# Wide attention: both score halves of the next tile ahead of the turn, exponentials in two buffers a head, turned copies between the maxima

## The chip, the cores and the metric

The kernel runs on all 8 cores of one Trainium2 chip. The metric is the device time of the slowest core in microseconds (us), as the median of several executions. Every core computes the layers described here; the span of each core is listed by the profile, and the page of the profile is that of the slowest one.

## The reference

The program is a chain of eight residual layers (four attentions, each followed by a feed-forward layer) on an input of 2 x 1024 tokens of width 128. The change touches only the attention of the second pair, with 8 heads of width 64, over all 1024 tokens of each of the two sequences and without a mask:

```python
    def _L1_attn_ref(x, W_qk, b_qk, W_v, b_v, W_out, b_out, ln_gamma, ln_beta):
        ...
        B, S, D_IN = (2, 512, 128)
        H, D_HEAD = (8, 64)
        ...
        qk = x @ W_qk + b_qk
        qk = qk.reshape(b, s, H, D_HEAD, 2)
        q, k = (qk[..., 0], qk[..., 1])
        v = (x @ W_v + b_v).reshape(b, s, H, D_HEAD)
        sim = jnp.einsum('bihd,bjhd->bhij', q, k) * scale
        attn = jax.nn.softmax(sim, axis=-1)
        o = jnp.einsum('bhij,bjhd->bihd', attn, v)
        o = o.reshape(b, s, V_DIM)
        y = _layernorm(o @ W_out + b_out, ln_gamma, ln_beta)
        return (y + x) * RSQRT2
```

The input drawn for this case has 2 sequences of 1024 tokens in place of the shape that stands in the first quoted line.

## The kernel before

The layer is the function `wide_attention`. Queries, keys and values are projected first; queries and keys are kept as a high and a low part, so that scores come from three products. The work is then cut into 32 tiles. A tile `T` is 128 queries (one `t` of eight) of one pair of heads of one sequence; the two heads of the pair are `h` = 0 and 1. Four tiles of one pair form a group (`qtile` = 4), whose number the code calls `half`; there are 8 groups.

For each tile the engines do this, and semaphores order them; nothing is scheduled by a planner, and each engine's order is the order in which its block is written:

- TensorE, `scores(T, half)` (L1035): queries by keys, for 512 of the 1024 keys (`half` = 0 or 1) and both heads, six multiplies. It waits until an exponential of the tile before has freed the banks.
- VectorE, `maxima(T, h)` (L1263): the negated maximum of 128 x 1024 scores of head h.
- ScalarE, `exponentials(T, h)` (L1177): the exponentials with that maximum as bias, into the buffer `wide_e` of the head, and their sums; an instruction that reads the accumulator follows.
- TensorE, `turn(T, h)` (L1053): 16 transposes of the exponentials into the banks 5 and 6.
- VectorE and ScalarE, `copy_turned(T, h)` (L1268 and L1182): each copies one of these two banks into `wide_et`. The next turn waits for both.
- TensorE, `attend(last_half, k)` (L1071): values of the group before by its turned exponentials, two of eight steps `k` with each tile, accumulated in bank 7. After the eighth, in the fourth tile of a group, ScalarE's `copy_u` (L1186) copies the result to `wide_u`.
- TensorE, `out_proj(last_half - 1, h)` (L1085): the output projection of the group before that one, one call for each head, in the first tile of a group from tile 8 on. It writes bank 7 too, so ScalarE's `copy_out` (L1192) has to copy the first head's result out before the second call starts, and the second's before the values' next group starts. GpSimd scales and adds the copies later.

The loop of TensorE runs scores, turn, scores, values, turn. The last group has functions of its own (`attend_last`, `out_last`), which use banks that the scores no longer need.

## Time and profile before

| What | Value |
|---|---|
| Median of 3 runs | 937.41 us (934.77 to 937.66) |
| Profiled execution, device time | 942.42 us |
| Its span, slowest core (core 4) | 940.6 us |
| Spans of the 8 cores | 923.8 to 940.6 us |
| Mean granted clock of the cores | 0.835 to 0.850 of full speed |
| TensorE, share of the span | 77% |
| VectorE | 66% |
| ScalarE | 51% |
| GpSimd | 12% |

The span runs from the first to the last instruction of the core and lies 1.8 us below the time of the same execution. Busy shares are means over all eight layers. PE is TensorE, PEld its weight loads, DVE VectorE, ACT ScalarE, POOL GpSimd. The granted clock is the share of TensorE's full 2.4 GHz. In a timeline neighbouring instructions of one line are merged (x2 is two of them), and square brackets tell the idle time of that engine just before and what ended it.

### The profile page before, as it was taken

The page shows a single profiled execution, that of the slowest core. Times are in us where ns is not written, and L with a number is a line of the kernel's source. Part 1 is how long each engine was busy: PE and PEld are TensorE (multiplying, and loading weights), DVE is VectorE, ACT ScalarE, POOL GpSimd, SP SyncE. Part 2 cuts the span into 40 slices and gives each one's busy share as a digit, 9 for nine tenths or more (in the row PEclk, how much of TensorE's full clock was granted, in tenths as well). Part 3 has the DMA queues.
Part 4 walks back from the last instruction along what each step waited for, and adds up shares of the span by engine and source line. Part 5 has one row for each costly group of instructions (what it writes and reads, how often), then busy time and mean ns, then how long its engine had stood idle before and what let it go on. Part 6 is the DMA issues. An engine that isn't in the chain of part 4 may idle for free. (4 is left out here: it accounts for less than half of the span.)

```text
span 940.6 us, 18057 instructions; the slowest of 8 cores (923.8 to 940.6 us)
## 1 busy us (share of the span) xinstructions
PE 720.8 (77%) x7182; PEld 448.2 (48%) x7188; DVE 619.0 (66%) x1275; ACT 479.1 (51%) x879; POOL 110.9 (12%) x164
## 2 busy tenths in 40 slices
PE   5746577799999972999762589899997856757858
PEld 2623534555555542788640134454443544622438
DVE  4879664566666656798853898777882137248637
ACT  3455353566666632232261289787888613132642
POOL 0000010011111100322020010201102003000013
PEclk9857688699999995699975599999999966577979
DMA  2000010000000004000047100000000002036000
GB/s 66 1 1 1 22 42 1 2 1 1 1 2 2 1 1 145 1 1 1 9 136 183 36 1 1 2 3 2 3 2 2 3 14 80 20 110 193 2 2 7
DMA packets 21009, 25.95 MB, mean 28 GB/s; under 512 B 3243, under 2 KB 16573, under 8 KB 20798
## 3 DMA queue, kind: packets, MB, share of 16 engines
q1 hardware_dynamic: 20926, 24.79, 9.2%
q8 instruction: 58, 0.95, 0.4%
q14 instruction: 25, 0.20, 0.1%
HBM read 18.76 MB, written 5.24 MB: 26 GB/s over the span
## 5 line engine op out<-in xcount | busy, mean ns | idle before, releaser
L2858 DVE TENSOR_REDUCE blm_tops<-psum 128x16 f32<-128x1024 f32 x128 | 150.5, 1218 | 29.5 <-PE psum L2551 29.0
L2708 ACT ACTIVATE blm_e<-psum 128x512 f32<-128x512 f32 x256 | 136.2, 618 | 6.6 <-PE psum L2575 4.9
L1177 ACT ACTIVATE wide_e<-psum,wide_minus_top 128x1024 f32<-128x1024 f32 x64 | 71.7, 1120 | 58.3 <-DVE wide_minus_top L1263 58.3
L1263 DVE TENSOR_REDUCE wide_minus_top<-psum 128x1 f32<-128x1024 f32 x64 | 75.4, 1220 | 23.2 <-PE psum L1035 23.2
L1268 DVE COPY wide_et<-psum 128x512 f32<-128x512 f32 x64 | 44.2, 691 | 46.5 <-PE psum L1053 46.5
L2551 PE MATMUL psum<-blk_k_stack,blk_q_stack 64*128 64x512 bf16 x256 | 55.1, 427 | 25.3 <-DMA blk_k_stack<-rows_blk 12.9
L2590 PE MATMUL psum<-blm_e,blk_v 128*32 128x256 f32 x1024 | 70.8, 395 | 0.3 <-ACT blm_e L2708 0.3
L2575 PE MATMUL psum<-blk_q_stack,blk_k_stack 64*128 64x256 bf16 x512 | 56.7, 285 | 16.8 <-ACT blk_ut L2727 11.1
L1053 PEld LDWEIGHTS psum<-identity,wide_e 64*128 64x128 f32 x1024 | 42.8, 147 | 32.0 <-issue 29.8
L1071 PE MATMUL psum<-wide_et,wide_v 128*64 128x512 f32 x224 | 55.3, 614 | 0.4
L273 PE MATMUL psum<-identity,x_norm 128*128 128x128 f32 x50 | 14.8, 449 | 51.4 <-DVE x_norm L208 51.4
L453 ACT ACTIVATE moe_gated<-psum,moe_w 128x512 f32<-128x512 f32 x34 | 23.4, 689 | 57.3 <-PE psum L54 57.3
L46 POOL TENSOR_TENSOR moe_w_part<-moe_w,moe_w_part 128x256 fp32r<-128x256 f32 x33 | 23.9, 728 | 220.9 <-DVE moe_w_part L41 220.9
L1053 PE MATMUL psum<-identity,wide_e 64*128 64x64 f32 x1024 | 49.5, 237 | 0.2
L2575 PEld LDWEIGHTS psum<-blk_q_stack,blk_k_stack 64*128 64x128 bf16 x512 | 19.3, 96 | 63.6 <-ACT blm_e L2708 33.1
L1035 PE MATMUL psum<-wide_k_high,wide_q_high 64*128 64x512 f32 x128 | 36.1, 527 | 14.9 <-ACT wide_e L1177 11.2
L414 PE MATMUL psum<-moe_w,moe_prod 128*128 128x128 f32 x336 | 46.5, 280 | 0.7 <-issue 0.4
L414 PEld LDWEIGHTS psum<-moe_w,moe_prod 128*128 128x128 f32 x336 | 45.1, 196 | 3.7 <-issue 1.0
L52 PE MATMUL psum<-moe_x_part,moe_w_part 128*128 128x512 f32 (+1 forms) x100 | 42.6, 426 | 4.6 <-DVE moe_w_part L41 4.3
L2727 ACT COPY blk_ut<-psum 128x512 f32<-128x512 f32 x64 | 38.7, 605 | 13.4 <-PE psum L2590 12.8
L1182 ACT COPY wide_et<-psum 128x512 f32<-128x512 f32 x64 | 37.6, 588 | 10.3 <-PE psum L1053 9.5
L2590 PEld LDWEIGHTS psum<-blm_e,blk_v 128*32 128x32 f32 x1024 | 27.2, 111 | 29.0 <-ACT blm_e L2708 12.0
(400 smaller groups left out, 1496.2 us busy)
## 6 DMA issues: line engine op xcount, KB each, us to landing
moe_w<-in_l1f_weights_dram SPq DMA_DIRECT2D x4, 774.0 KB, 8.9
moe_w<-in_l3f_weights_dram SPq DMA_DIRECT2D x4, 768.0 KB, 7.8
rows_blk<-blk_ut SPq DMA_DIRECT2D x4, 384.0 KB, 3.0
blk_l2a_consts<-in_l2a_consts_dram SPq DMA_DIRECT2D x1, 1089.0 KB, 5.0
rows_blk<-blk_ut SPq DMA_DIRECT2D x4, 256.0 KB, 3.2
blk_q_stack<-rows_blk SPq DMA_DIRECT2D x8, 128.0 KB, 2.8
blk_k_stack<-rows_blk SPq DMA_DIRECT2D x8, 128.0 KB, 2.8
rot_k_stack<-rows_rot SPq DMA_DIRECT2D x8, 128.0 KB, 2.9
```

The lines of the kernel that those rows point to most:

```text
L52: pe.matmul(out, left_high, right_high, start=True, stop=False)
L414: mm = pe.matmul(y_ps[n % 2][:, j * P:(j + 1) * P], prod[n % (lag + 1)][:, j * P:(j + 1) * P], w[:, e, 2 * P:3 * P], start=True, stop=True)
L1053: mm = pe.transpose(turn_ps[j][:, k * dh:(k + 1) * dh], e[h][rows, k // TPC ^ swap, at:at + P], c.ident[rows, dh * j:dh * j + dh])
L1071: mm = pe.matmul(u_ps[dh * h:dh * h + dh, :], v[:, b * TPB + k, at:at + dh], et[half % 2][:, h, k, :], start=(k == 0), stop=(k == TPB - 1))
L1177: act.activation(e[h][:, :, :], score_ps(T, h), ACT.Exp, bias=minus_top[:, T, h:h + 1], accum_out=l[:, T, h:h + 1]).then_inc(exp_ready, 1)
L1263: dve.tensor_reduce(minus_top[:, T, h:h + 1], score_ps(T, h), AX.XY, ALU.max, negate=True).then_inc(top_ready, 1)
L1268: dve.tensor_copy(turned_to(T, h, 0), by_key_tile(turn_ps[0])).then_inc(et_dve, 1)
L2551: mm = pe.matmul(out[:, h, :], q_stack[rows_of(h), gp, t * P:(t + 1) * P], k_stack[rows_of(h), gp, lo:lo + BANK], start=True, stop=True)
L2575: mm = pe.matmul(out[h][:, at:at + 2 * P], k_stack[rows_of(h), gp, keys], q_stack[rows_of(h), gp, q], start=True, stop=inside)
L2590: mm = pe.matmul(av_ps[32 * j:32 * j + 32, h * 2 * P:(h + 1) * 2 * P], v_window(n, 2 * p + h, 4 * half + j), e[(16 * n + part) % 3][:, h, ...
L2708: act.activation(out, shared("exp", n, x, h), ACT.Exp, scale=SCALE).then_inc(exp_done, 1)
L2858: dve.tensor_reduce(tops[n % 2][:, 2 * p:2 * p + 2, t, lo // BLK:(lo + BANK) // BLK], src.rearrange("p h (b j) -> p h b j", j=BLK), AX.X, ...
```

## The change

On TensorE the second half of the next tile's scores moves ahead of the turn of head 0, so that both halves stand together. The exponentials of odd and even tiles go to different buffers, and an exponential waits for the turn two tiles back and not for the last one. ScalarE copies both output projections ahead of the first turn, and the turn of head 1 behind both exponentials. VectorE copies the turn of head 0 between the two maxima.

```diff
-        e = [sb(f"e{h}", [P, 2, BANK]) for h in range(2)]
+        e = [[sb(f"e{k}{h}", [P, 2, BANK]) for h in range(2)] for k in range(2)]
...
                 if k == 0:
                     out_proj(last_half - 1, 0)
-                turn(T, 0)
+                if T + 1 < tiles:
+                    scores(T + 1, 1)
                 if k == 0:
                     out_proj(last_half - 1, 1)
-                if T + 1 < tiles:
-                    scores(T + 1, 1)
+                turn(T, 0)
                 attend(last_half, k)
                 attend(last_half, k + 1)
                 turn(T, 1)
...
             def exponentials(T, h):
                 act.wait_ge(top_ready, 2 * T + h + 1)
-                if T:
-                    act.wait_ge(turned, 2 * (T - 1) + h + 1)
-                act.activation(e[h][:, :, :], score_ps(T, h), ACT.Exp, bias=minus_top[:, T, h:h + 1],
+                if T >= 2:
+                    act.wait_ge(turned, 2 * (T - 2) + h + 1)
+                act.activation(e[T % 2][h][:, :, :], score_ps(T, h), ACT.Exp, bias=minus_top[:, T, h:h + 1],
                                accum_out=l[:, T, h:h + 1]).then_inc(exp_ready, 1)
...
                 if projects:
                     copy_out(T // qtile - 2, 0)
+                    copy_out(T // qtile - 2, 1)
                 copy_turned(T, 0)
-                if projects:
-                    copy_out(T // qtile - 2, 1)
                 if T + 1 < tiles:
                     exponentials(T + 1, 0)
                 if T % qtile == qtile - 1 and T >= qtile:
                     copy_u(T // qtile - 1)
-                copy_turned(T, 1)
                 if T + 1 < tiles:
                     exponentials(T + 1, 1)
+                copy_turned(T, 1)
...
             for T in range(tiles):
+                if T + 1 < tiles:
+                    maxima(T + 1, 0)
                 copy_turned(T, 0)
                 if T + 1 < tiles:
-                    for h in range(2):
-                        maxima(T + 1, h)
+                    maxima(T + 1, 1)
                 copy_turned(T, 1)
```

`turn` reads `e[T % 2][h]` accordingly. One line fewer stands in ScalarE's loop, so that VectorE's lines carry numbers lower by one after the change.

TensorE's order in a plain tile from the second group on; L1035 is `scores`, L1053 `turn`, L1071 `attend`, and the semaphores waited for stand in brackets. The rows with a minus are the order before, those with a plus the new one.

```order
-L1053 MATMUL psum<-identity,wide_e 128x64 [waits wide_et_dve,wide_et_act,wide_exp]
-L1053 MATMUL psum<-identity,wide_e 128x64 x15
-L1035 MATMUL psum<-wide_k_high,wide_q_high 128x512 [waits wide_exp]
-L1035 MATMUL psum<-wide_k_high,wide_q_high 128x512
-L1035 MATMUL psum<-wide_k_high,wide_q_low 128x512 x2
-L1035 MATMUL psum<-wide_k_low,wide_q_high 128x512 x2
+L1035 MATMUL psum<-wide_k_high,wide_q_high 128x512 [waits wide_exp]
+L1035 MATMUL psum<-wide_k_high,wide_q_high 128x512
+L1035 MATMUL psum<-wide_k_high,wide_q_low 128x512 x2
+L1035 MATMUL psum<-wide_k_low,wide_q_high 128x512 x2
+L1053 MATMUL psum<-identity,wide_e 128x64 [waits wide_et_dve,wide_et_act,wide_exp]
+L1053 MATMUL psum<-identity,wide_e 128x64 x15
```

The turn of head 0, 16 transposes, has moved behind the six multiplies of the second half of scores, and directly ahead of the values.

ScalarE's order at the end of a group and in the first tile of the next, before; L1177 is an exponential, L1186 `copy_u`, L1182 `copy_turned`, L1192 `copy_out`.

```order
L1177 ACTIVATE wide_e,wide_l<-psum,wide_minus_top 128x1024 [waits wide_turned,wide_top]
L1186 COPY wide_u<-psum 128x512 [waits wide_av]
L1182 COPY wide_et<-psum 128x8x64 [waits wide_turned]
L1177 ACTIVATE wide_e,wide_l<-psum,wide_minus_top 128x1024 [waits wide_turned,wide_top]
L1192 COPY wide_outs<-psum 128x512 [waits wide_out]
L1182 COPY wide_et<-psum 128x8x64 [waits wide_turned]
L1192 COPY wide_outs<-psum 128x512 [waits wide_out]
L1177 ACTIVATE wide_e,wide_l<-psum,wide_minus_top 128x1024 [waits wide_turned,wide_top]
```

The same place after the change:

```order
L1186 COPY wide_u<-psum 128x512 [waits wide_av]
L1177 ACTIVATE wide_e,wide_l<-psum,wide_minus_top 128x1024 [waits wide_turned,wide_top]
L1182 COPY wide_et<-psum 128x8x64 [waits wide_turned]
L1192 COPY wide_outs<-psum 128x512 [waits wide_summed,wide_out] x2
L1182 COPY wide_et<-psum 128x8x64 [waits wide_turned]
L1177 ACTIVATE wide_e,wide_l<-psum,wide_minus_top 128x1024 [waits wide_turned,wide_top] x2
```

Only the exponential of head 1 now stands between the copy of the values' output and the copy of the turn of head 1, and both copies of projections stand together ahead of the next copy of a turn.

VectorE's order over a tile and a half, before; L1263 is a maximum, L1268 `copy_turned`.

```order
L1263 TENSOR_REDUCE wide_minus_top<-psum 128x1 [waits wide_scored]
L1263 TENSOR_REDUCE wide_minus_top<-psum 128x1
L1268 COPY wide_et<-psum 128x8x64 [waits wide_turned] x2
L1263 TENSOR_REDUCE wide_minus_top<-psum 128x1 [waits wide_scored]
L1263 TENSOR_REDUCE wide_minus_top<-psum 128x1
```

And after the change, with the line numbers lower by one:

```order
L1267 COPY wide_et<-psum 128x8x64 [waits wide_turned]
L1262 TENSOR_REDUCE wide_minus_top<-psum 128x1
L1267 COPY wide_et<-psum 128x8x64 [waits wide_turned]
L1262 TENSOR_REDUCE wide_minus_top<-psum 128x1 [waits wide_scored]
L1267 COPY wide_et<-psum 128x8x64 [waits wide_turned]
L1262 TENSOR_REDUCE wide_minus_top<-psum 128x1
```

A maximum and a copy now alternate: the copy of head 0's turn lies between the two maxima of the next tile.

## Rows read from the trace of the kernel before

**Rows 1.** The page, head and section 1: busy time, share of the span, instructions.
```profile
span 940.6 us, 18057 instructions; the slowest of 8 cores (923.8 to 940.6 us)
PE 720.8 (77%) x7182; PEld 448.2 (48%) x7188; DVE 619.0 (66%) x1275; ACT 479.1 (51%) x879; POOL 110.9 (12%) x164
```

**Rows 2.** The page, section 5: groups by line; busy, mean ns, idle before.
```profile
L1177 ACT ACTIVATE wide_e<-psum,wide_minus_top 128x1024 f32<-128x1024 f32 x64 | 71.7, 1120 | 58.3 <-DVE wide_minus_top L1263 58.3
L1268 DVE COPY wide_et<-psum 128x512 f32<-128x512 f32 x64 | 44.2, 691 | 46.5 <-PE psum L1053 46.5
```

**Rows 3.** Timeline, one plain tile: start us, us, engine, line, operation.
```profile
303.09 2.35 DVE L1263 TENSOR_REDUCE wide_minus_top<-psum 128x1 f32<-128x1024 f32 x2 [0.47 <-PE psum L1035]
...
304.35 1.11 ACT L1177 ACTIVATE wide_e<-psum,wide_minus_top 128x1024 f32<-128x1024 f32 x1 [1.84 <-DVE wide_minus_top L1263]
...
305.60 0.59 ACT L1182 COPY wide_et<-psum 128x512 f32<-128x512 f32 x1
...
305.61 0.50 PE L1035 MATMUL psum<-wide_k_high,wide_q_high 64*128 64x512 f32 x2
...
306.08 1.12 ACT L1177 ACTIVATE wide_e<-psum,wide_minus_top 128x1024 f32<-128x1024 f32 x1
...
306.44 0.71 PE L1053 MATMUL psum<-identity,wide_e 64*128 64x64 f32 x16
...
307.35 0.50 PE L1035 MATMUL psum<-wide_k_high,wide_q_high 64*128 64x512 f32 x2 [0.20 <-ACT wide_e L1177]
...
308.35 1.23 DVE L1263 TENSOR_REDUCE wide_minus_top<-psum 128x1 f32<-128x1024 f32 x1 [0.47 <-PE psum L1035]
```

**Rows 4.** Stretches of the stage: length, busy time by engine, granted clock (PEclk).
```profile
157.20:163.30 6.10, 4.03 (x48) 3.16 (x46) 3.65 (x5) 3.38 (x6) 0.00 (x0) 0.74 0.00 0
169.10:175.50 6.40, 4.69 (x50) 3.72 (x48) 3.62 (x4) 3.38 (x6) 0.00 (x0) 0.50 0.01 3
205.84:228.80 22.96, 21.84 (x224) 12.50 (x224) 15.07 (x18) 14.96 (x27) 4.56 (x5) 1.00 0.01 1
```

**Rows 5.** Timeline of VectorE around a group's first tile.
```profile
313.62 2.36 DVE L1263 TENSOR_REDUCE wide_minus_top<-psum 128x1 f32<-128x1024 f32 x2 [0.47 <-PE psum L1035]
...
320.64 2.36 DVE L1263 TENSOR_REDUCE wide_minus_top<-psum 128x1 f32<-128x1024 f32 x2 [1.43 <-PE psum L1035]
...
326.04 1.23 DVE L1263 TENSOR_REDUCE wide_minus_top<-psum 128x1 f32<-128x1024 f32 x1 [0.47 <-PE psum L1035]
```

**Rows 6.** Timeline, other engines in the same group's first tile.
```profile
315.99 0.58 ACT L1186 COPY wide_u<-psum 128x512 f32<-128x512 f32 x1
...
316.94 0.83 PE L1085 MATMUL psum<-wide_l1a_w_out,wide_u 64*128 64x128 f32 x6
...
318.03 0.60 ACT L1192 COPY wide_outs<-psum 128x512 f32<-128x512 f32 x1
```

**Rows 7.** Timeline, an early tile at the lower clock.
```profile
169.07 2.36 DVE L1263 TENSOR_REDUCE wide_minus_top<-psum 128x1 f32<-128x1024 f32 x2 [0.96 <-PE psum L1035]
...
171.35 0.68 DVE L1268 COPY wide_et<-psum 128x512 f32<-128x512 f32 x1
...
171.59 0.80 PE L1035 MATMUL psum<-wide_k_high,wide_q_high 64*128 64x512 f32 x2 [1.71 <-ACT wide_e L1177]
...
173.03 1.06 PE L1053 MATMUL psum<-identity,wide_e 64*128 64x64 f32 x16
...
173.85 0.78 PE L1035 MATMUL psum<-wide_k_high,wide_q_high 64*128 64x512 f32 x2
...
175.52 1.23 DVE L1263 TENSOR_REDUCE wide_minus_top<-psum 128x1 f32<-128x1024 f32 x1 [0.69 <-PE psum L1035]
```

**Rows 8.** Timeline of TensorE after the last scores.
```profile
335.59 0.71 PE L1053 MATMUL psum<-identity,wide_e 64*128 64x64 f32 x16
...
336.23 1.94 PE L1071 MATMUL psum<-wide_et,wide_v 128*64 128x512 f32 x8
...
338.10 0.71 PE L1053 MATMUL psum<-identity,wide_e 64*128 64x64 f32 x16
```

More of the change, by code:

```diff
@@ L1052, in turn @@
                         rows = slice(dh * j, dh * j + dh)
-                        mm = pe.transpose(turn_ps[j][:, k * dh:(k + 1) * dh], e[h][rows, k // TPC ^ swap, at:at + P],
+                        mm = pe.transpose(turn_ps[j][:, k * dh:(k + 1) * dh], e[T % 2][h][rows, k // TPC ^ swap, at:at + P],
                                           c.ident[rows, dh * j:dh * j + dh])
```

## The prediction

> **What bounds the kernel now.** I read the views in this order: the page's head, its costliest groups, the timeline of one plain tile, the stretches by granted clock, and the timelines around a group's first tile, of an early tile and of the stage's end. The page's head gives the span of the profiled execution, 940.6 us, and TensorE as the busiest engine over the whole program [rows 1]; that share covers eight layers and says nothing about this stage. The costliest groups show two engines of wide attention that stand idle by turns: ScalarE waits 58.3 us in front of the exponentials, all of it for VectorE's maxima, and VectorE waits 46.5 us in front of its copies of turned exponentials, for TensorE [rows 2]. So the stage is a loop of dependences through three engines. It has 32 tiles, and I count a tile's period from its maxima to the maxima of the next.
>
> In a plain tile the reader can add up the loop [rows 3]. From the start of the maximum of head 0 to the start of its exponential is 1.26 us (303.09 to 304.35). From there to the exponential of head 1 is 1.73 (306.08); ScalarE's copy of the tile before (from 305.60) lies between. From that exponential's start to the second half of scores is 1.27 (307.35), from there to the next maximum 1.00 (308.35). The sum is 5.26 us, the period. Neither the second maximum nor VectorE's copy is in it. TensorE isn't the limit either: scores to turn takes 0.83 start to start (305.61 to 306.44), turn to values 0.64 (335.59 to 336.23), values to turn 1.87 (to 338.10) [rows 3, 8]. Two score halves, two turns and one stretch of values make 2 x 0.83 + 2 x 0.64 + 1.87 = 4.81 us of the 5.26.
>
> Two kinds of tile differ. The first of each group of four, from tile 8 on, takes 7.02 us (313.62 to 320.64) and the one after it 5.40 (to 326.04) [rows 5]: the copy of the values' output (315.99, 0.58 us) delays the second exponential, and the second half of scores waits behind the second output projection, which waits for the copy out of the first (318.03, 0.60 us) [rows 6]. It repeats six times; a group of four takes 22.96 us at a granted clock of 1.00, 2.4 GHz [rows 4]. The first tiles run at 0.74 and then 0.50 [rows 4]; at 0.50, 1.2 GHz, the period is 6.45 us (169.07 to 175.52) [rows 7], because TensorE must end the first half of scores (1.44 to the turn at 173.03) and that turn (0.82, to 173.85) before the second half starts.
>
> **The change, part by part.** No instruction is added or removed; what changes is order and buffers.
>
> *The two buffers.* They drop a wait of the exponential for the turn of the tile before. Today's idle time in front of L1177 ends with the maxima in all of its 58.3 us [rows 2], so the wait was never the last one and dropping it gives 0 in the old order. In the new one, worked out below, the second turn of a tile ends at 3.05 and the exponential that would need its buffer could start at 3.01: one buffer would cost 0.1 us a tile, two keep it at 0.
>
> *A plain tile, new order.* I set the start of the maximum of head 0 to 0. The turn of head 0 now stands behind the second half of scores, which started at -1.00, so it starts at -0.17 and ends 0.71 later, at 0.54. The maximum holds VectorE for 1.14 (two and the step to the copy take 169.07 to 171.35, so 2.28 for two) [rows 7]; the copy starts at 1.14 and takes 0.69 less the 0.08 by which neighbours on VectorE overlap, 0.61; the second maximum starts at 1.75, its exponential at 1.75 + 1.26 = 3.01, the second half of scores at 3.01 + 1.27 = 4.28, and the next maximum at 5.28. TensorE: values at 0.47, second turn at 2.34, first half of the next scores at 2.98 (its exponential started at 1.26 and lets it go at 2.52), free at 3.81, so 0.47 us early. The loop has traded ScalarE's copy and the first exponential for VectorE's copy and the second maximum: 5.28 against 5.26. Some 20 plain tiles at 0.02 are **+0.4 us**. Where the copy would find its turn late (later than 1.14), the stall would pass into the second maximum at once; today it has 0.6 us of cover.
>
> *The group's first tile.* In the tile before it, the copy of the values' output moves between the two exponentials. Values end at 0.47 + 1.94 = 2.41, the copy takes 0.58 to about 3.03, and the exponential of head 1 can't start before 3.01 anyway: hidden, the cover being the second maximum. Without that cover it costs its 0.58. The first output projection follows the first half of scores at 3.81 and takes some 0.9 us (six of its eight passes are seen in 0.83) [rows 6]. I let the second half of scores start at 4.45 instead of 4.28, so the maximum comes at 5.45. ScalarE's copy out starts when the projection is done, 4.8, and ends at 5.4; the second projection runs from 5.5 to 6.4, the second copy out to 7.0. The turn of head 0 is now queued behind both on TensorE, and VectorE's and ScalarE's copies wait for it: it ends at about 6.9, VectorE's copy starts at 6.95, the second maximum at 7.55, its exponential at 8.8, the scores at 10.1. TensorE itself is slower: values at 7.0 (they wait for the copy out), turn at 8.9, first half at 9.5, second half not before 10.3, and the next maximum at 11.3. Before, the same two periods took 12.42 (313.62 to 326.04) [rows 5]. That is 1.1 us each, six times: **-6.6 us**. The bounds come from the projection's durations. With both at the 0.71 that the turn takes for its burst of short multiplies [rows 8] the same steps give 11.0 for the pair, -8.5 in all; if the projections and the scores next to them slow each other by 0.3 more, 11.6, -4.9.
>
> *The early tiles.* At 0.50 the new loop has the same 4.28 up to the second half of scores, then 1.67 (173.85 to 175.52) [rows 7]: 5.95 against 6.45. TensorE's first half is done in time: second turn at 1.87, first half at 2.69, free at 4.13. Two tiles at 0.50 give 0.5 each; two at a mixed clock (0.74 in the first) [rows 4] I put at 0.3. The very first pair of scores no longer waits for the turn between its halves, 0.82 at most [rows 7], I take 0.6. Sum **-2.2 us**, between -1.5 (all at 1.2 GHz) and -5.6 (below).
>
> *The end.* Behind the last scores TensorE is the limit, values and turns following each other without a gap [rows 8]. One turn that was done ahead of those scores is now behind them: **+0.6 us** (its 0.64). ScalarE's copy for tile 30 ends at about 4.8, where TensorE reaches the turn of tile 31 anyway; if it is late, add up to 0.3.
>
> Sum: -6.6 - 2.2 + 0.4 + 0.6 = -7.8 us. The profiled execution took 942.42 us (1.8 around its span), so 934.6 for one like it; it lies 5.0 us above the median of the runs, 937.41. The stage's periods depend on no other core and on no transfer, so I take the difference over: 937.4 - 7.8 = **929.6 us**. What follows the stage begins when it ends and moves with it.
>
> **The rivals.**
>
> *The clock rises earlier.* Today TensorE stands idle for 1.71 us in front of the first half of scores of an early tile [rows 7]; in the new order the second turn lies there and the gaps are shorter. If tiles 1 to 4 then run at 2.4 GHz they take 4 x 5.28 = 21.1 instead of some 25.1 us (two of about 6.1, two of 6.45), and with 0.6 at the start and 1.0 in the fifth the early part gives 5.6 instead of 2.2: 926.2 us. For it: 0.74 was granted in tiles with scores and turns alone [rows 4]. Against it: the same work at the same share kept it at 0.50 in the next [rows 4]. The Trainium skill, TensorE: Matmul & The Clock Gate, Part 4 (PE-mode transpose), says that the higher clock does not engage for transposes. By that rule these tiles, with many turns in them, would stay low until the values join, and the early part would give 1.5 and not 2.2; the 0.74 speaks against it and the 0.50 doesn't, and nothing in my sum hangs on it. 14 in 100.
>
> *The gain at the group's first tile doesn't come.* Projections, turn and values now stand in one line on TensorE and the second maximum waits for the turn through VectorE's copy. If the pair of periods stays at 12.4, only -2.2 + 1.0 is left: 936.2 us, no difference that can be measured. For it: TensorE needs 2 x 4.81 plus two projections, some 11.3, close to what I claim. Against it: nothing in the new line waits for the second exponential any more. 9 in 100.
>
> *Slower: the turn comes late in every tile.* The ScalarE copy of the second turn now stands behind the second exponential. That ends at 4.27, the copy at about 4.8, and the next tile's first turn wants to start at 5.11 on TensorE. The slack is 0.3 us, and another 0.6 lies between the turn's end and the copy that VectorE puts between the maxima. Should the two be used up and a tile be late by more than 7.8 / 25 = 0.3 us, the kernel is slower; at 0.5 us a tile it ends at 937.4 - 7.8 + 12.5 = 942.1 us. The rows speak against it with 0.9 us of slack together [rows 3]. 6 in 100.
>
> **How the numbers follow.** The forecast itself has 66 in 100, the rivals 14, 9 and 6, and 5 are left for something between -3 and -5 us or just under the limit. A measurement of this kernel tells about 0.3% (2.8 us) from no change. Faster: 66 + 14 + 4 = 84; within: 9 + 1 = 10; slower: 6. The forecast's own bounds are 937.4 - 8.5 - 2.2 + 1.0 = 927.7 and 937.4 - 4.9 - 1.5 + 1.3 = 932.3; with the clock's rival the low end is 937.4 - 8.5 - 5.6 + 1.0 = 924.3. Towards the second rival I go to 934.5, which leaves out about 2 in 10.
>
> **What would show it.** In the new profile VectorE alternates maximum and copy without idle time between them, plain tiles have a period of 5.2 to 5.4 us, a group of four takes about 21.9 us instead of 22.96, copy of the values' output lies wholly in front of the second exponential, and the stretch from the last maxima to the end of the stage is 0.6 us longer. ScalarE's idle time in front of the exponentials (1.84 us a tile in rows 3) falls to some 0.6, as its copy of the first turn now lies there, and some 1.0 appears in front of that copy. I am wrong if a plain tile's copy on VectorE shows idle time ahead of it, if the first tile of a group and its successor together take over 12 us, or if the granted clock falls below 1.00 after the values have joined.

## The result and the profile after

The changed kernel takes 927.87 us (median of 20 runs, the profiled execution 925.86), the kernel before on the same chip 938.07 us; the ratio is 0.9884, with an interval of 0.9866 to 0.9901, some 10.9 us. The prediction said 929.6, a gain of 7.8 us. Where cores of one die showed a lower granted clock than the rest, a run is left out of the ratios, and below such cores are left out too. Page of the changed kernel: the head, and from section 5 the lines that answer to [rows 1] and [rows 2], with those of the maxima and of ScalarE's copies of turns.

```profile
span 924.1 us, 18055 instructions; the slowest of 8 cores (913.2 to 924.1 us)
...
L1262 DVE TENSOR_REDUCE wide_minus_top<-psum 128x1 f32<-128x1024 f32 x64 | 78.0, 1220 | 45.3 <-PE psum L1035 45.3
L1177 ACT ACTIVATE wide_e<-psum,wide_minus_top 128x1024 f32<-128x1024 f32 x64 | 71.5, 1116 | 18.7 <-DVE wide_minus_top L1262 18.5
...
L1182 ACT COPY wide_et<-psum 128x512 f32<-128x512 f32 x64 | 37.2, 582 | 31.4 <-PE psum L1053 31.4
...
L1267 DVE COPY wide_et<-psum 128x512 f32<-128x512 f32 x64 | 43.9, 687 | 13.9 <-PE psum L1053 12.8
```

The last two kinds in the kernel before, the maxima and ScalarE's copies of turns:

```profile
L1263 DVE TENSOR_REDUCE wide_minus_top<-psum 128x1 f32<-128x1024 f32 x64 | 75.4, 1220 | 23.2 <-PE psum L1035 23.2
L1182 ACT COPY wide_et<-psum 128x512 f32<-128x512 f32 x64 | 37.6, 588 | 10.3 <-PE psum L1053 9.5
```

The reader sees that waits have mostly moved. ScalarE stands idle for 18.7 us in front of the exponentials instead of 58.3, and VectorE for 13.9 in front of its copies instead of 46.5; but ScalarE now waits 31.4 us for turns instead of 10.3, and VectorE 45.3 for scores instead of 23.2. The busy times are nearly as before. Where the time was gained can't be read from these sums. It shows in where each tile's loop closes. One plain tile, core 0, in order of time; columns as in [rows 3].

```profile
185.52 1.23 DVE L1262 TENSOR_REDUCE wide_minus_top<-psum 128x1 f32<-128x1024 f32 x1 [1.55 <-PE psum L1035]
...
186.01 0.59 ACT L1182 COPY wide_et<-psum 128x512 f32<-128x512 f32 x1 [1.07 <-PE psum L1053]
...
186.66 0.68 DVE L1267 COPY wide_et<-psum 128x512 f32<-128x512 f32 x1
...
186.78 1.11 ACT L1177 ACTIVATE wide_e<-psum,wide_minus_top 128x1024 f32<-128x1024 f32 x1 [0.18 <-DVE wide_minus_top L1262]
...
187.26 1.22 DVE L1262 TENSOR_REDUCE wide_minus_top<-psum 128x1 f32<-128x1024 f32 x1
...
188.29 0.47 PE L1035 MATMUL psum<-wide_k_high,wide_q_high 64*128 64x512 f32 x2
188.50 1.11 ACT L1177 ACTIVATE wide_e<-psum,wide_minus_top 128x1024 f32<-128x1024 f32 x1 [0.52 <-DVE wide_minus_top L1262]
...
190.77 1.22 DVE L1262 TENSOR_REDUCE wide_minus_top<-psum 128x1 f32<-128x1024 f32 x1 [1.55 <-PE psum L1035]
```

VectorE does maximum, copy, maximum with no idle time between. The second maximum starts 1.74 after the first (1.75 worked out), the second exponential 1.24 later, the next maximum at 5.25 (5.28 worked out). ScalarE's idle time in front of the two exponentials is 0.18 + 0.52 = 0.70 (some 0.6 foreseen), and 1.07 stands in front of its copy of the turn (some 1.0 foreseen).

The same core, the group's end and its first tile. L1186 copies the values' output, L1085 is a projection, L1192 its copy.

```profile
193.13 0.59 ACT L1186 COPY wide_u<-psum 128x512 f32<-128x512 f32 x1
...
193.76 1.12 ACT L1177 ACTIVATE wide_e<-psum,wide_minus_top 128x1024 f32<-128x1024 f32 x1
...
196.11 1.22 DVE L1262 TENSOR_REDUCE wide_minus_top<-psum 128x1 f32<-128x1024 f32 x1 [1.53 <-PE psum L1035]
...
197.80 0.69 DVE L1267 COPY wide_et<-psum 128x512 f32<-128x512 f32 x1 [0.47 <-PE psum L1053]
...
198.03 1.94 PE L1071 MATMUL psum<-wide_et,wide_v 128*64 128x512 f32 x8 [0.27 <-ACT wide_outs L1192]
...
202.10 1.23 DVE L1262 TENSOR_REDUCE wide_minus_top<-psum 128x1 f32<-128x1024 f32 x1 [0.75 <-PE psum L1035]
```

The pair that took 12.42 us in [rows 5] now takes 5.34 and 5.99, from 190.77 over 196.11 to 202.10, so 11.33 (11.3 forecast). The copy at 193.13 is over before the exponential at 193.76 starts.

A word on names. [rows 5] number a period by its maxima, so the 7.02 there and the 5.34 here are the same period, from tile 8's maxima to tile 9's (and likewise in every later group), and so are the 5.40 and the 5.99. In the sections below a period is named by the loop iteration whose copies lie in it: the first of the pair is the group's last tile, the second the group's first tile. The sum of the pair doesn't depend on the names.

The group of four beginning there, core 0, columns as in [rows 4]:

```profile
196.11:217.94 21.83, 20.42 (x224) 12.47 (x225) 14.78 (x17) 15.34 (x27) 4.56 (x4) 1.00 0.01 2
```

It takes 21.83 us instead of 22.96 at the same clock of 1.00, so 1.13 us less; over six groups that is 6.8 us. The stage's end, core 0: the last tile's first maximum, and VectorE's last instruction of the stage.

```profile
316.53 1.22 DVE L1262 TENSOR_REDUCE wide_minus_top<-psum 128x1 f32<-128x1024 f32 x1 [1.56 <-PE psum L1035]
...
333.67 1.13 DVE L1304 SCALAR_TENSOR_TENSOR x_norm_t<-psum,wide_rl,x_norm_t 128x128 f32<-128x128 f32 x4 [1.94 <-PE psum L1110]
```

From 316.53 to 334.80 is 18.27 us.

For the kernels below I took the same three stretches from VectorE's timeline of each core of the profiled execution: from tile 0's first maximum to tile 6's (T0 to T6), on to tile 31's, and on to the end of that last instruction. Means over the undisturbed cores, in us. The first two rows and the result come from one chip, `one_buffer` to `scores_ahead` from a second, `before_fed` and `changed_fed` from a third, and `changed_again`, `group_only`, `mixed` and `mixed_fed` from a fourth. Every ratio below is to the kernel before on the same chip; that kernel's trace is from the first only.

| kernel | T0 to T6 | T6 to T31 | T31 to end | sum |
|---|---|---|---|---|
| before | 44.4 | 143.0 | 17.8 | 205.2 |
| changed | 40.3 | 136.3 | 18.3 | 194.8 |
| changed_again | 41.4 | 136.3 | 18.3 | 195.9 |
| one_buffer | 42.0 | 142.6 | 18.3 | 203.0 |
| vector_old | 47.5 | 153.6 | 17.7 | 218.8 |
| maxima_first | 44.5 | 141.7 | 19.1 | 205.3 |
| scores_ahead | 41.6 | 133.9 | 19.4 | 194.9 |
| group_only | 44.1 | 141.6 | 17.8 | 203.5 |
| before_fed | 39.8 | 143.0 | 17.8 | 200.6 |
| changed_fed | 40.3 | 136.3 | 18.3 | 194.8 |
| mixed | 41.7 | 133.6 | 18.6 | 193.9 |
| mixed_fed | 38.7 | 133.6 | 18.6 | 190.9 |

The middle stretch is the same on every core within some 0.1 us and from execution to execution; the first varies by core (before 42.9 to 45.9, changed 39.3 to 42.1). The stage accounts for 10.4 us: 4.1 in the early tiles, 6.7 in the middle, and 0.5 lost at the end. That is close to the 10.9 of the ratio, but it isn't the same measure: the cores' spans in the two profiles differ by 13.5 us on average, and the other 3.1 lie outside the stage, where one core differs from another by up to 14 us in a single profile.

The first stretch has two parts that behave differently: up to tile 1's maximum, and the five tiles from there (T1 to T6). Up to tile 1 a core takes one of two times, a short one where a clock of 1.00 was granted in all of it, and one 1.4 to 1.8 us longer where its mean was 0.86 to 0.89:

| kernel | short | long | cores with the short | T1 to T6, mean | granted clock in it |
|---|---|---|---|---|---|
| before | 13.3 | 14.8 | 2 of 8 | 29.99 | 0.67 to 0.82 |
| changed | 12.7 to 12.8 | 14.2, 14.5 | 6 of 8 | 27.13 | 0.76 to 0.94 |
| group_only (early tiles in the old order) | 13.3 | 14.8 to 15.1 | 3 of 8 | 29.82 | 0.67 to 0.82 |
| changed_again | 12.8 | 14.1 to 14.5 | 2 of 8 | 27.45 | 0.81 to 0.94 |
| before_fed | 13.3 | 14.8 | 7 of 8 | 26.33 | 1.00 |
| changed_fed | 12.7 | 14.2 to 14.5 | 1 of 6 | 26.25 | 1.00 |

How many cores get the short time doesn't follow the order: 6 and 2 of 8 in two executions of the changed kernel, 2 and 7 of 8 in the kernel before and in `before_fed`, which does the same up to there. So some 0.7 of the 4.1 us of the early tiles is luck of these two profiles; like compared with like, the new order is worth 0.3 to 0.6 us there.

### The profile page after: what moved, and what is told of

Read it like the earlier page. It is cut to its first block and busy times, and to the rows that moved or that the text cites. A ratio compares the mean times of both kernels' runs of the same rounds, so it can differ in the third digit from the quotient of the medians.

```text
span 924.1 us, 18055 instructions; the slowest of 8 cores (913.2 to 924.1 us)
## 1 busy us (share of the span) xinstructions
PE 703.0 (76%) x7182; PEld 441.1 (48%) x7188; DVE 616.1 (67%) x1275; ACT 482.0 (52%) x879; POOL 110.8 (12%) x164
## 3 DMA queue, kind: packets, MB, share of 16 engines
HBM read 18.76 MB, written 5.24 MB: 26 GB/s over the span
## 5 line engine op out<-in xcount | busy, mean ns | idle before, releaser
L1262 DVE TENSOR_REDUCE wide_minus_top<-psum 128x1 f32<-128x1024 f32 x64 | 78.0, 1220 | 45.3 <-PE psum L1035 45.3
L1177 ACT ACTIVATE wide_e<-psum,wide_minus_top 128x1024 f32<-128x1024 f32 x64 | 71.5, 1116 | 18.7 <-DVE wide_minus_top L1262 18.5
L1053 PEld LDWEIGHTS psum<-identity,wide_e 64*128 64x128 f32 x1024 | 41.6, 140 | 32.9 <-issue 24.7
L1071 PE MATMUL psum<-wide_et,wide_v 128*64 128x512 f32 x224 | 54.2, 604 | 1.6 <-ACT wide_outs L1192 1.6
L1182 ACT COPY wide_et<-psum 128x512 f32<-128x512 f32 x64 | 37.2, 582 | 31.4 <-PE psum L1053 31.4
L1267 DVE COPY wide_et<-psum 128x512 f32<-128x512 f32 x64 | 43.9, 687 | 13.9 <-PE psum L1053 12.8
L273 PE MATMUL psum<-identity,x_norm 128*128 128x128 f32 x50 | 14.8, 449 | 50.5 <-DVE x_norm L208 50.5
L1053 PE MATMUL psum<-identity,wide_e 64*128 64x64 f32 x1024 | 46.9, 228 | 6.1 <-DVE wide_et L1267 6.1
L2727 ACT COPY blk_ut<-psum 128x512 f32<-128x512 f32 x64 | 38.7, 605 | 13.6 <-PE psum L2590 13.1
L52 PE MATMUL psum<-moe_x_part,moe_w_part 128*128 128x512 f32 (+1 forms) x100 | 42.1, 421 | 4.5 <-DVE moe_w_part L41 4.2
L1035 PE MATMUL psum<-wide_k_high,wide_q_high 64*128 64x512 f32 x128 | 31.7, 481 | 12.2 <-ACT wide_e L1177 9.7
```

The lines of the kernel that those rows point to most:

```text
L52: pe.matmul(out, left_high, right_high, start=True, stop=False)
L1053: mm = pe.transpose(turn_ps[j][:, k * dh:(k + 1) * dh], e[T % 2][h][rows, k // TPC ^ swap, at:at + P], c.ident[rows, dh * j:dh * j + dh])
L1071: mm = pe.matmul(u_ps[dh * h:dh * h + dh, :], v[:, b * TPB + k, at:at + dh], et[half % 2][:, h, k, :], start=(k == 0), stop=(k == TPB - 1))
L1177: act.activation(e[T % 2][h][:, :, :], score_ps(T, h), ACT.Exp, bias=minus_top[:, T, h:h + 1], accum_out=l[:, T, h:h + 1]).then_inc(exp_re ...
L1262: dve.tensor_reduce(minus_top[:, T, h:h + 1], score_ps(T, h), AX.XY, ALU.max, negate=True).then_inc(top_ready, 1)
L1267: dve.tensor_copy(turned_to(T, h, 0), by_key_tile(turn_ps[0])).then_inc(et_dve, 1)
```

## The experiments

Each edit is against the changed kernel unless said otherwise.

**One buffer of exponentials a head, new order.** Does the buffering matter, or only the order?

```diff
-                if T >= 2:
-                    act.wait_ge(turned, 2 * (T - 2) + h + 1)
-                act.activation(e[T % 2][h][:, :, :], score_ps(T, h), ...
+                if T:
+                    act.wait_ge(turned, 2 * (T - 1) + h + 1)
+                act.activation(e[h][:, :, :], score_ps(T, h), ...
```

> The new orders on all engines, but one buffer of exponentials a head, as before the change. My account: in a plain tile the turn of head 1 ends just as the second exponential starts (177.98 and 178.01 us in the profile of the changed kernel), so plain tiles keep their 5.25 us to within 0.05. After a group's first tile the second exponential (199.66) runs ahead of that turn (ends 200.61), and with one buffer it waits about 1.0 us, of which 0.7 reach the scores, since TensorE starts them only at 201.21. Six such places: 4 us, with the plain tiles' 0 to 1 some 4 to 5 us over the changed kernel, 932 to 933 us. Rival: the buffers are worth nothing and the order is everything: 928 us. Second rival: the overlap of the buffers is the gain and without them the kernel is back at 937 us.

Measured: ratio 0.9965 (0.9940 to 0.9989) against the kernel before; the middle stretch is 6.4 us longer than in the changed kernel, where I had expected 4 to 5 in all. A plain tile on core 4:

```profile
211.06 1.23 DVE L1262 TENSOR_REDUCE wide_minus_top<-psum 128x1 f32<-128x1024 f32 x1 [1.63 <-PE psum L1035]
...
213.32 0.72 PE L1053 MATMUL psum<-identity,wide_e 64*128 64x64 f32 x16
...
214.13 1.12 ACT L1177 ACTIVATE wide_e<-psum,wide_minus_top 128x1024 f32<-128x1024 f32 x1 [0.60 <-PE psum L1053]
...
216.40 1.23 DVE L1262 TENSOR_REDUCE wide_minus_top<-psum 128x1 f32<-128x1024 f32 x1 [1.64 <-PE psum L1035]
```

The second exponential waits for the turn of the tile before, which ended at 214.04, and the tile takes 5.34 us: the 0.1 a tile that the prediction worked out. At a group's first tile it waits longer, as that turn stands behind two projections and the values:

```profile
203.46 1.11 ACT L1177 ACTIVATE wide_e<-psum,wide_minus_top 128x1024 f32<-128x1024 f32 x1 [1.23 <-PE psum L1053]
```

This tile takes 6.88 us instead of 5.99. Six times 0.9 is 5.3 us, which the prediction did not count. Without the second buffers the new order gains 0.4 us in the middle stretch, with them 6.7.

**VectorE's old order: copy, both maxima, copy.**

```diff
-                if T + 1 < tiles:
-                    maxima(T + 1, 0)
                 copy_turned(T, 0)
                 if T + 1 < tiles:
-                    maxima(T + 1, 1)
+                    for h in range(2):
+                        maxima(T + 1, h)
```

> The changed kernel with VectorE in its old order: copy of the first turn, both maxima, copy of the second turn. My account: the turn of head 0 now ends 0.45 us after the scores, so a copy ahead of the maxima puts 1.1 us in front of the first and 0.5 in front of the second one; plain tiles take about 5.74 instead of 5.25 us, and in a group's first tile, where the turn stands behind both projections, the maxima come 1.1 later. In all 14 to 20 us over the changed kernel, 942 to 948 us, slower than the kernel before. Rival: copies of turns are off the path and VectorE's order is worth under 2 us (928 to 930).

Measured: ratio 1.0191 (1.0156 to 1.0226), slower than the kernel before. VectorE of core 4 from tile 8's maxima to tile 9's:

```profile
198.54 0.69 DVE L1267 COPY wide_et<-psum 128x512 f32<-128x512 f32 x1 [2.20 <-PE psum L1053]
199.15 2.34 DVE L1262 TENSOR_REDUCE wide_minus_top<-psum 128x1 f32<-128x1024 f32 x2
...
205.95 0.69 DVE L1267 COPY wide_et<-psum 128x512 f32<-128x512 f32 x1 [3.75 <-PE psum L1053]
206.56 2.34 DVE L1262 TENSOR_REDUCE wide_minus_top<-psum 128x1 f32<-128x1024 f32 x2
```

The copy waits for its turn, and the maxima are queued behind the copy although their scores are there. A plain tile takes 5.74 us, as worked out, and the period in these rows 7.41 instead of 5.34. The middle stretch grows by 17.3 and the early tiles by another 7.2, together more than the 14 to 20 that I had expected. The new order of TensorE and ScalarE by itself is a loss; it pays only with VectorE's.

**Both maxima first, then both copies.** This takes the copy out of the loop altogether.

```diff
                 if T + 1 < tiles:
-                    maxima(T + 1, 0)
+                    for h in range(2):
+                        maxima(T + 1, h)
                 copy_turned(T, 0)
-                if T + 1 < tiles:
-                    maxima(T + 1, 1)
```

> The changed kernel with both maxima first and then both copies on VectorE. It takes VectorE's copy out of the path from the first maximum to the second exponential, 0.61 us. My account: a second path of nearly the same length takes its place: first copy done at 2.97 after the first maximum's start, second turn at 3.01, first half of scores 0.52 later, second half 0.78 after that, next maximum 1.0 on: 5.31 us against 5.25. So 0 to 3 us over the changed kernel. Rival: only the path through VectorE's copy counts, and the tile falls by up to 0.6 us to about 4.7: 13 us less, 915 us.

Measured: ratio 1.0036 (1.0000 to 1.0072), no different from the kernel before. Core 4:

```profile
209.34 0.68 DVE L1267 COPY wide_et<-psum 128x512 f32<-128x512 f32 x1
...
210.17 0.71 PE L1053 MATMUL psum<-identity,wide_e 64*128 64x64 f32 x16 [0.79 <-DVE wide_et L1267]
210.66 0.50 PE L1035 MATMUL psum<-wide_k_high,wide_q_high 64*128 64x512 f32 x2
```

The loop closes another way: the later copy on VectorE releases the turn of head 1 (TensorE idle 0.79), and the next scores stand behind that turn. A plain tile takes 5.28 (5.31 expected). The miss is the group's last tile, 6.16 instead of 5.35, where a projection stands in the same line on TensorE; against the changed kernel the middle loses 5.4 us, where I had expected 0 to 3 in all, the early tiles 4.2 and the end 0.8.

**Scores of head 0 two tiles ahead, both maxima first.** The next scores no longer stand behind the turn.

```diff
+            scores(1, 0)
...
-                if T + 1 < tiles:
-                    scores(T + 1, 0)
...
+                if T + 2 < tiles:
+                    scores(T + 2, 0)
                 turn(T, 1)
```

> As maxima_first, and on TensorE the first half of the scores after next moves ahead of the turn of head 1, so that it waits for the first exponential and not behind that turn. My account: the first half of scores starts at 2.5, the turn of head 1 at 3.3, the second half at 3.82, the next maximum at 4.82 us: plain tiles 4.8 to 4.9 instead of 5.25, TensorE the next limit (its steps sum to 4.6). Around a group's first tile TensorE is the limit already and little changes. Some 19 to 23 tiles by 0.4: 6 to 10 us under the changed kernel, 918 to 922 us. Rival: TensorE is the limit in plain tiles as well, and nothing is gained (928 us); or the copies of the second turn, now late, hold the next turn up and it gets slower.

Measured: ratio 0.9899 (0.9874 to 0.9924), against 0.9884 for the changed kernel: no further gain, where I had expected 6 to 10 us. Core 4:

```profile
203.21 2.36 DVE L1263 TENSOR_REDUCE wide_minus_top<-psum 128x1 f32<-128x1024 f32 x2
...
206.61 0.66 PE L1053 MATMUL psum<-identity,wide_e 64*128 64x64 f32 x16
...
208.06 2.35 DVE L1263 TENSOR_REDUCE wide_minus_top<-psum 128x1 f32<-128x1024 f32 x2
```

The tile takes 4.85 us (4.82 expected): TensorE's own 4.81 from [rows 3, 8] now sets it. However, the group's last tile takes 5.74 and the first 6.03, so that the middle wins only 2.4 us. The end takes 1.1 us more and the early tiles 1.3, which gives all of it back.

**The early tiles in the old order.** For T < 6 all three engines keep the order before, with the new buffers.

```diff
+                old = T < 6
+                if old:
+                    turn(T, 0)
...
-                turn(T, 0)
+                if not old:
+                    turn(T, 0)
```

> The changed kernel, but the iterations of tiles 0 to 5 in the old order on all three engines (the two buffers stay). My account: the early tiles and the rest add up separately. Over the eight cores the stretch from the first maximum to that of tile 6 took 44.4 us before and 40.3 after, so this kernel lies 4 us over the changed one and 6.3 under the one before, a ratio of 0.993 to before, with 44 us again in that stretch and 136.3 from tile 6 to tile 31. Rival: the early difference is chance of the executions and their clock, and the ratio stays at 0.988.

Measured: ratio 1.0036, interval 0.9897 to 1.0174, so nothing is settled by time. On the two undisturbed cores of the profile the early tiles take 40.8 and 43.8, the middle stretch 136.3 on both: the middle gain doesn't depend on the early tiles. On the early ones two cores are too few; `group_only` below has the same early tiles on eight.

**Work added for TensorE in tiles 0 to 3, in the kernel before and in the changed one.** Four multiplies a tile of 64x512, whose results nobody reads; nothing else is changed.

```diff
+            def feed(k):
...
+                for h in range(2):
+                    pe.matmul(u_ps[dh * h:dh * h + dh, :], v[:, k, h * dh:h * dh + dh], v[:, 0, :], start=True, stop=True)
...
+                if T < qtile:
+                    feed(k)
+                    feed(k + 1)
                 attend(last_half, k)
```

> The kernel before, with four multiplies of the values' shape (64 x 512, operands from the values) added after the scores in each of tiles 0 to 3, where no values are due; their results are thrown away. My account: the early part of the change's gain is the granted clock. With these multiplies the clock rises to 2.4 GHz, and tiles 1 to 5 take 5.26 us each instead of 5.1 to 6.45, in spite of 1.9 us more of work for TensorE: 39.6 to 41.1 us from the first maximum to that of tile 6 instead of 44.4, 3 to 5 us less in all. Rival: the clock stays at 1.2 GHz, and the added work makes TensorE the limit: over 6.5 us a tile, 46 us or more, the kernel slower by 2 us or more.

> The changed kernel with the same added multiplies, results thrown away. My account: all cores take 5.25 us a tile from tile 1 on and about 39.0 us from the first maximum to that of tile 6, instead of 39.3 to 42.1 (mean 40.3): 1.3 us under the changed kernel. Against before_fed the early tiles then differ by under 1.5 us, all of it ahead of tile 1, which shows that order alone is worth nothing in these tiles at the full clock. Rival: order itself is worth the 4 us, and the early stretches of the two fed kernels differ by 3 us or more.

Measured: by time 1.0045 (0.9763 to 1.0327) and 0.9936 (0.9841 to 1.0031), too wide to tell, so only the traces speak, and a gain of the whole time isn't shown. A stretch of the early tiles on core 4, columns as in [rows 4]; behind POOL stands the granted clock. The kernel before:

```profile
153.50:182.00 28.50, 21.13 (x207) 16.39 (x208) 15.71 (x20) 14.09 (x25) 0.00 (x0) 0.62 0.00 1
```

The changed kernel, same core and stretch:

```profile
153.50:182.00 28.50, 22.61 (x240) 15.24 (x240) 18.49 (x23) 17.29 (x31) 0.00 (x0) 0.76 0.01 1
```

`before_fed`:

```profile
153.50:182.00 28.50, 27.31 (x290) 14.38 (x286) 20.35 (x23) 17.48 (x31) 0.00 (x0) 1.00 0.01 1
```

`changed_fed`:

```profile
153.50:182.00 28.50, 25.97 (x286) 14.43 (x284) 19.91 (x23) 18.26 (x32) 0.00 (x0) 0.99 0.01 1
```

With more work in them the early tiles of the kernel before run at 2.4 GHz on all cores (0.99 or 1.00 granted), at 5.26 to 5.28 us a tile, and T1 to T6 falls from 29.99 to 26.33. T0 to T6 falls by 4.6 us, but 0.9 of that lies ahead of tile 1's maximum, where nothing was added yet: seven cores happened to have the short time there instead of two. The changed kernel with the same work has 5.24 to 5.26 us a tile on its undisturbed cores, and T1 to T6 falls by 0.9, from 27.13 to 26.25. Its T0 to T6 stays at 40.3, where I had expected 39.0, as only one core had the short time. At the full clock and with this work, then, the order is worth nothing from tile 1 on. Without the work it even costs a little there: from tile 1 to tile 2, cores of the kernel before at a granted 1.00 take 5.10 to 5.12 us, cores of the changed one 5.25. At 1.2 GHz it is worth 0.5 us a tile; changed kernel, core 4:

```profile
161.97 1.23 DVE L1262 TENSOR_REDUCE wide_minus_top<-psum 128x1 f32<-128x1024 f32 x1 [2.38 <-PE psum L1035]
...
167.91 1.23 DVE L1262 TENSOR_REDUCE wide_minus_top<-psum 128x1 f32<-128x1024 f32 x1 [2.12 <-PE psum L1035]
```

That is 5.94 us (5.95 forecast) against 6.45 in [rows 7], both at a granted 0.50. And the new order also gets more of the full clock: from T1 to T6 the granted clock is 0.67 to 0.82 on the cores of the kernel before, 0.76 to 0.94 on those of the changed one, and on another chip 0.67 to 0.82 in the old order (`group_only`) against 0.81 to 0.94 in the new (`changed_again`).

**Scores two tiles ahead, mended at the group's end.** On top of the edit of `scores_ahead`: the values' output is copied behind both exponentials, the first projection follows the second half of scores, the second projection follows the turn of head 0, ScalarE copies its result behind its copy of that turn, and the last group's first values go back behind the last turn of tile 30. Two of these places:

```diff
                 turn(T, 0)
+                if k == 0:
+                    out_proj(last_half - 1, 1)
...
-                if T % qtile == qtile - 1 and T >= qtile:
-                    copy_u(T // qtile - 1)
                 if T + 1 < tiles:
                     exponentials(T + 1, 1)
+                if T % qtile == qtile - 1 and T >= qtile:
+                    copy_u(T // qtile - 1)
```

> scores_ahead with three places mended: the last group's first values stay behind the last turn of tile 30, as in the changed kernel; the copy of the values' output goes behind both exponentials; the first projection behind the second half of scores and the second behind the turn of head 0. My account: plain tiles 4.85 us, the last tile of a group 4.9 instead of 5.74, the first tile some 6.5 instead of 6.03, the stage's end 18.3 instead of 19.4. A group takes 21.1 us against 21.83 of the changed kernel; early tiles as in scores_ahead, 1.3 over. 3 to 5 us under the changed kernel, a ratio of 0.983 to 0.986 to before. Rival: TensorE, idle in the group's first tile for the chain of two projections and their copies, gives all of it back, and the ratio is 0.988 or above.

Measured: the times give no ratio. In the trace the middle takes 138.0 to 138.1 us on six cores and 139.7 and 144.7 on the two others (why isn't known), worse than without the mending. Core 4:

```profile
218.69 2.35 DVE L1264 TENSOR_REDUCE wide_minus_top<-psum 128x1 f32<-128x1024 f32 x2
...
222.20 1.94 PE L1071 MATMUL psum<-wide_et,wide_v 128*64 128x512 f32 x8 [0.77 <-ACT wide_outs L1193]
...
226.31 2.36 DVE L1264 TENSOR_REDUCE wide_minus_top<-psum 128x1 f32<-128x1024 f32 x2
```

The group's last tile falls to 4.85, and the first rises to 7.62 (218.69 to 226.31), as the values wait 0.77 us for a copy of a projection that is done late. The pair is 12.46; the wait has only moved.

**Scores ahead in plain tiles, the changed order around a group's end; and the same with the added work.**

```diff
+            def ahead(T):
+                return 4 <= T < 30 and T % qtile != 3
...
+                if ahead(T):
+                    scores(T + 2, 0)
                 turn(T, 1)
```

VectorE does both maxima first in the same tiles. `mixed_fed` has `T < 30` without the lower bound, and `feed`.

> From tile 4 to 29, except in the last tile of a group, the orders of scores_ahead (both maxima first, the first half of the scores after next ahead of the turn of head 1); everywhere else the orders of the changed kernel. My account: two tiles of each group fall from 5.25 to 4.85, the last and first tile of a group keep 5.34 and 5.99, since TensorE is the limit around the projections; a group takes 21.0 us against 21.83, the stage's end 18.3. From tile 6 to 31 about 131 us against 136.3; 5 us under the changed kernel, a ratio of 0.982 to 0.984 to before. Rival: what the plain tiles gain comes back at the change between the orders, as in scores_ahead2 (12.46 for a pair): 136 us or more in that stretch.

> As mixed, with these orders from tile 0 on and the added multiplies of before_fed in tiles 0 to 3 (results thrown away). My account: with the clock at 2.4 GHz the early tiles take 4.85 us as well, 37 to 39 us from the first maximum to that of tile 6 against 40.3 of the changed kernel: 7 us under the changed kernel in all, a ratio of 0.980 to 0.982. Rival: the added multiplies make TensorE the limit in these tiles, 5.2 us each, and the early stretch stays at 39 to 41.

Measured: 0.9864 (0.9838 to 0.9891) and 0.9872 (0.9837 to 0.9906), where the changed kernel has 0.9925 on this chip. The medians of the runs behind the ratios are 928.8, 930.4 and 932.5 us; all six of `mixed` lie below all six of the changed kernel on this chip. I had expected 0.982 to 0.984 and 0.980 to 0.982, so both missed. Core 4 of `mixed`, the group's last tile:

```profile
211.97 0.69 DVE L1272 COPY wide_et<-psum 128x512 f32<-128x512 f32 x1 [1.15 <-PE psum L1053]
212.72 1.23 DVE L1267 TENSOR_REDUCE wide_minus_top<-psum 128x1 f32<-128x1024 f32 x1
212.80 0.71 PE L1053 MATMUL psum<-identity,wide_e 64*128 64x64 f32 x16
...
215.43 0.59 ACT L1191 COPY wide_u<-psum 128x512 f32<-128x512 f32 x1 [0.19 <-PE psum L1071]
```

Plain tiles take 4.85, but this one 5.69 instead of 5.34. Its turn starts 0.08 after the maximum, and all behind it is late: values, copy of the values' output, second exponential. So the middle is 133.6 us and not 131 as I had expected, 2.7 below the changed kernel. In the stage `mixed_fed` gains another 3.0, in the early tiles; its whole time doesn't show that.

**The new order at the group's first tile alone.**

```diff
+                old = not (T % qtile == 0 and T >= 2 * qtile)
```

with the order before where `old` holds, on all three engines.

> The new orders in the first tile of each group from tile 8 on alone, the old ones in all other tiles (two buffers throughout). My account: plain tiles are worth the same in both orders (5.26 and 5.25), the gain from tile 6 to 31 lies at the groups' first tiles. The copy of the values' output stays in front of the turned copy here and costs its 0.3, so a pair takes 11.6 us against 12.42 before and 11.33 changed: 138 us from tile 6 to 31 against 143.0 and 136.3, and the early tiles as before. 5 us under the kernel before, 0.995. Rival: the gain comes from the new order in every tile, or needs the new order in the tile ahead of it, and this kernel stays within 1 us of 143.

Measured: 0.9961 (0.9929 to 0.9993); the middle takes 141.6, where I had expected 138. Core 4:

```profile
220.24 1.23 DVE L1275 TENSOR_REDUCE wide_minus_top<-psum 128x1 f32<-128x1024 f32 x1 [2.28 <-PE psum L1035]
...
225.31 0.71 PE L1053 MATMUL psum<-identity,wide_e 64*128 64x64 f32 x16
225.81 0.50 PE L1035 MATMUL psum<-wide_k_high,wide_q_high 64*128 64x512 f32 x2
226.82 2.35 DVE L1275 TENSOR_REDUCE wide_minus_top<-psum 128x1 f32<-128x1024 f32 x2
```

The tile takes 6.58 (220.24 to 226.82) and the one before it 5.60, together 12.18, where the kernel before takes 12.42. In the last rows the next tile, in the old order again, puts its turn (225.31) ahead of the scores that the next maxima wait for; in the new order that turn is behind them. Nearly all the gain at the group's first tile needs the new order in the tiles on either side.

This kernel also has both buffers everywhere, and the old order in all other tiles. Its plain tiles take 5.26 to 5.27 us as before, so the buffers alone give nothing there, as the prediction said. Its early stretch, T0 to T6, takes 44.1 us against 41.4 in the changed kernel on the same chip and 44.4 in the kernel before: the early gain comes with the order and not with the buffers.

**The changed kernel again, beside the last three.** No edit.

> The changed kernel itself once more, on the chip of the three others, as their measure: a ratio of 0.987 to 0.990 to before, 136.3 us from tile 6 to tile 31 on every core whose clock is undisturbed, and early tiles that vary between cores with their granted clock (39 to 42 us), as theory and rivals alike expect.

Measured: 0.9925 (0.9895 to 0.9955), some 7.0 us. The middle stretch and the end are the same to 0.1 us; only the early tiles differ (41.4 and not 40.3).

## Why the prediction came out as it did

The measured 10.9 us lie between the forecast of 7.8 and the 11.2 of its first rival, the earlier clock, and inside the stated range. In the stage the terms came out as follows.

- **A plain tile**: right. 5.25 where 5.28 was worked out, and the steps that close the loop within 0.03 us of it; TensorE, off that path, is up to 0.2 early (its next scores start at 2.77, not 2.98). `vector_old`, `maxima_first` and `scores_ahead` moved the loop to other paths, and the periods of the same account came out at 5.74 (5.74 expected), 5.28 (5.31) and 4.85 (4.82).
- **The group's first tile, -6.6**: right, 11.33 for the pair against 11.3, and middle stretch -6.7 against -6.2. It isn't the gain of an edit at one tile: `group_only` gets 1.4 of it, `one_buffer` 0.4.
- **The two buffers**: this step failed at the group's first tiles. The prediction said "one buffer would cost 0.1 us a tile, two keep it at 0". The 0.1 is right for plain tiles; in the group's first tile the turn is late by two projections, and one buffer costs 0.9. The forecast sum wasn't touched, since the kernel has two.
- **The early tiles, -2.2**: mis-sized. They measured -4.1 in this profile and -2.7 on the other chip (`changed_again` against the old order in `group_only`). The start was forecast at -0.6, and like compared with like it is -0.3 to -0.6; the -1.3 of this pair of profiles holds 0.7 of luck. The five tiles behind it were forecast at -1.6 and measured -2.9 and -2.4. The loop at 1.2 GHz is right (5.94 against 5.95). What was too small is the share of the rival, "the clock rises earlier": it came in part, with 0.76 to 0.94 granted from T1 to T6 instead of 0.67 to 0.82. The Trainium skill, TensorE: Matmul & The Clock Gate, Part 4 (PE-mode transpose), has the higher clock not engage for transposes. Here core 0 of the changed kernel was granted 1.00 from 153.66 to 164.17 us, two tiles of scores and transposes alone, with turns of 0.65 to 0.72 us, the durations of 2.4 GHz in [rows 8]; for tiles in which scores and transposes are mixed the measurement decides, and no run here has transposes by themselves.
- **The end, +0.6**: right, +0.5.
- **The rival "slower"**: the slack it spoke of is there. No idle time stands ahead of VectorE's copies in plain tiles. What happens without that slack shows in `mixed`, where a turn comes 0.3 us later and the tile grows by 0.35.
- Open: the new order brings both a shorter period at 1.2 GHz and more of the full clock, and how the 2.4 to 2.9 us of the five early tiles divide between the two isn't measured. Nor is it shown what makes the clock of one core rise earlier than that of another. VectorE's new order alone, with TensorE and ScalarE as before, wasn't tried.

## What to carry to other kernels

Write a loop of several engines as one closed path with the start of each instruction, and read what stands in line on each engine; that account gave the period of plain tiles here within 0.1 us in every order tried. An exception to the pattern, such as a group's end, needs an account of its own, with its neighbours: most misses of this case lay there. An order of TensorE and ScalarE that loses by itself (`vector_old`, +2%) is a gain once VectorE's order goes with it (-1%), so such parts can't be judged one by one. And where cores differ in granted clock, compare like cores, or the luck of one profile passes for an effect.

## What the runs showed of the hardware

The clock granted to TensorE answered to added work. Four multiplies of 64x512 a tile, useless by themselves, brought a stretch of the early tiles of the kernel before from 0.62 to 1.00 on core 4, and on the mean of the cores the five tiles from T1 to T6 became 3.7 us shorter although more was computed. The two executions were on different chips, but no profile without the added work has all cores at 1.00 there, and `before_fed` has all eight. Which cores run at which clock differs from execution to execution, while everything at 1.00 repeats to 0.1 us.
